# Re-loaded adjacency columns in regions of 1024, and four consecutive rows per partition

## The diff under test

The panels of A are read with four consecutive rows on each partition, `(n p q)` where it was `(n q p)`, so that x, h, y and the output rows move as one 2 KB piece per partition for plain blocks. The tiles of 128 columns of a plain block are then every fourth column, and TensorE transposes `even` with that step. The quad blocks are put together in pairs of adjacent blocks (regions of 1024 columns), whose squares are loaded at once, 256 columns (1 KB) per row where there were 128 (512 B); VectorE takes eight tiles of them, one after another, and there are two buffers of a whole region. `colsum` shrinks to two panels and is added up in `coltotal` each panel. The chunk buffers go: h is made in place in `acc2`, and y tiles are loaded into columns of `acc2` that have been projected (the last three into `even`). The blocks of the last panel are finished in another order. The loads of `even`, of the squares and of `odd` wait for the transposes, the VectorE transposes and the low halves that read the buffer last, where they waited for the products. ScalarE and VectorE loop over two panels. Arithmetic is unchanged apart from that.

```diff
+    PLAIN_REGIONS, QUAD_REGIONS = (0, 3, 4, 7), (1, 2, 5, 6)
+    REGION = 2 * BW
+    SPAN = REGION // Q
+    REGION_UNITS = 2 * PAIR
+    REGIONS = len(QUAD_REGIONS)
+    QUAD_TILES = TILES // 2
+    FINISHED_IN = {2: 0, 4: 2, 5: 1, 6: 4, 7: 3, 8: 6, 9: 5, 10: 8, 11: 7, 12: 10, 13: 9, 14: 12, 15: 11}
+    TAIL = (11, 13, 15)
...
-    adj_panels = adj.rearrange("(n q p) j -> n p q j", p=P, q=Q)
-    adj_squares = adj.rearrange("(n i r) j -> n r i j", i=BW // S, r=S)
+    assert sorted(FINISH_ORDER) == list(range(BLOCKS))
+    adj_panels = adj.rearrange("(n p q) j -> n p q j", p=P, q=Q)
+    adj_squares = adj.rearrange("(n b r q) j -> n r q b j", b=Q, r=S, q=Q)
...
+    def plain(c):
+        return c % 2 == 0
     def block_of(b):
         m = b // 2
-        return 2 * m + (b + m) % 2
-    def plain(c):
-        return c % 2 == 0
+        return 2 * (PLAIN_REGIONS if plain(b) else QUAD_REGIONS)[m // 2] + m % 2
+    def quad_rows(rows_of, c, a):
+        region, half = QUAD_REGIONS[c // Q], c // 2 % 2
+        return rows_of.rearrange("(g a m s) d -> g a s m d", a=Q, m=2 * Q, s=S)[region, a][:, Q * half:Q * half + Q, :]
+    def flat(tiles):
+        return tiles.rearrange("p q d -> p (q d)")
+    def place(c):
+        return Q * (c // 2) + (0 if plain(c) else QUAD_TILES)
...
-        colsum = sb("colsum", [P, TILES, PANELS])
-        rowsum = sb("rowsum", [P, Q, BLOCKS])
+        colsum = sb("colsum", [P, TILES, 2])
+        coltotal = sb("coltotal", [P, TILES])
+        rowsum = sb("rowsum", [P, 2, Q, BLOCKS])
         even = sb("even", [P, BUFS, Q, BW])
         odd = sb("odd", [P, BUFS, Q, BW])
-        squares = sb("squares", [P, BUFS, BW // S, P])
+        squares = sb("squares", [P, BUFS, BW // S, SPAN])
...
-        def chunk_buffer(c):
-            return c % 2 if c < BLOCKS - 1 else 0
-        def moves_before(c):
-            return sum(1 if plain(e) else Q for e in range(c) if chunk_buffer(e) == chunk_buffer(c) and e != BLOCKS - 2)
-        def as_tiles(b):
-            cols = acc2[:, BW * block_of(b):BW * block_of(b) + BW]
+        def chunk_tile(c):
+            if c == BLOCKS - 2:
+                return rows[:, :, :]
+            if c in TAIL:
+                return even[:, 0, TAIL.index(c), :].rearrange("p (q d) -> p q d", d=D)
+            return x_sb[:, place(c):place(c) + Q, :]
+        def y_sem(c):
+            return y_loaded[2 + TAIL.index(c) if c in TAIL else c % 2]
+        def moves_until(c):
+            return sum(1 if plain(e) else Q for e in range(c + 1) if y_sem(e) is y_sem(c))
+        def kept_tiles(b):
+            first = P * place(b)
             if plain(b):
-                return cols.rearrange("p (a m s) -> p a m s", a=Q, m=Q)
-            return cols.rearrange("p (m a s) -> p a m s", a=Q, m=Q)
-        def as_columns(bank):
-            return bank[:, :].rearrange("p (a m s) -> p a m s", a=Q, m=Q)
+                return acc2[:, first:first + BW]
+            half = b // 2 % 2
+            region = acc2[:, first - half * BW:first - half * BW + REGION].rearrange("p (m a s) -> p a m s", a=Q, s=S)
+            return region[:, 2 * half:2 * half + 2]
+        def as_kept(b, bank):
+            if plain(b):
+                return bank[:, :]
+            return bank[:, :].rearrange("p (a m s) -> p a m s", a=2, s=S)
...
+            def load_region(p, j):
+                wait(sp, col_t_done, HALF * p + 2 * Q * (j - 1))
+                first_col = REGION * QUAD_REGIONS[j]
+                for a in range(Q):
+                    quad = first_col + SPAN * a
+                    sp.dma_start(squares[S * a:S * a + S, j % BUFS].rearrange("p (q b) w -> p q b w", b=Q),
+                                 adj_squares[p][:, :, :, quad:quad + SPAN]).then_inc(squares_loaded[j % BUFS], 16)
             def load_pairs(p, buf):
                 for m in range(PAIRS):
                     slot = m % BUFS
-                    before = UNITS * p + PAIR * (m - BUFS)
                     plain_col, quad_col = BW * block_of(2 * m), BW * block_of(2 * m + 1)
-                    wait(sp, col_used, before + Q + 1)
+                    wait(sp, transposed, HALF * p + Q * (m - 1))
                     sp.dma_start(even[:, slot], adj_panels[p][:, :, plain_col:plain_col + BW]
                                  ).then_inc(even_loaded[slot], 16)
                     if first_panel(p) and m == 0:
                         load_x(1)
-                    wait(sp, col_used, before + PAIR - 1)
-                    for a in range(Q):
-                        quad = quad_col + P * a
-                        sp.dma_start(squares[S * a:S * a + S, slot], adj_squares[p][:, :, quad:quad + P]
-                                     ).then_inc(squares_loaded[slot], 16)
+                    if m % 2 == 0:
+                        load_region(p, m // 2)
                     if first_panel(p) and m < 2:
                         load_x(m + 2)
-                    wait(sp, col_used, before + PAIR)
+                    wait(sp, row_lo_done, UNITS * p + PAIR * (m - 1))
...
-                return nc.tensor.transpose(tr[k // 2 % 2][:, P * t:P * t + P], source[:, P * tile:P * tile + P],
-                                           ident[:, :])
+                return nc.tensor.transpose(tr[k // 2 % 2][:, P * t:P * t + P],
+                                           source.rearrange("p (k c) -> p c k", c=Q)[:, tile, :], ident[:, :])
...
+                tiles = acc2[:, P * place(c):P * place(c) + BW]
+                tiles = tiles.rearrange("p (k c) -> p c k", c=Q) if plain(c) else tiles.rearrange("p (c k) -> p c k", c=Q)
                 for q in range(Q):
...
+                if c in TAIL:
+                    act.wait_ge(transposed, HALF * LAST + Q * (PAIRS - 1))
+                    act.wait_ge(row_lo_done, UNITS * LAST + PAIR * (PAIRS - 2) + Q)
+                else:
+                    act.wait_ge(cols_projected, FINISH_ORDER.index(c) + 1)
+                act.wait_ge(y_stored, 16 * (LAST if block_of(c) == LAST - 1 else LAST - 1))
...
+                slot = j % BUFS
+                if k % REGION_UNITS == 1:
+                    dve.wait_ge(squares_loaded[slot], 16 * Q * (REGIONS // BUFS * p + j // BUFS + 1))
+                t = k % REGION_UNITS // 2
                 nc.vector.transpose(col_t[k // 2 % 2][:, :].rearrange("p (i s) -> p i s", s=S),
                                     squares[:, slot, :, S * t:S * t + S]).then_inc(col_t_done, 1)
```

More of the change, by code:

```diff
@@ L119, in gnn_layer_kernel @@
         hp_lo = sb("hp_lo", [P, 2, Q, D], F32R)
-        chunk = sb("chunk", [P, 2, Q, D])
         rows = sb("rows", [P, Q, D])
         out1_sb = sb("out1_sb", [P, BW])
[L123 to L128, removed]
+        mean_var = out1_sb[:, 0:2 * TILES].rearrange("p (t v) -> p t v", v=2)
+        var_eps = out1_sb[:, 2 * TILES:3 * TILES]
+        std = out1_sb[:, 3 * TILES:4 * TILES]
+        rstd = out1_sb[:, 4 * TILES:5 * TILES]
+        stats = out1_sb[:, 5 * TILES:5 * TILES + 12 * Q].rearrange("p (t v) -> p t v", v=6)
+        newton = out1_sb[:, 6 * TILES:6 * TILES + 4 * Q].rearrange("p (n t) -> p n t", n=2)
         row_deg, row_max, row_safe, row_rdeg = (sb(n, [P, Q]) for n in ("row_deg", "row_max", "row_safe", "row_rdeg"))
-        col_deg, col_max, col_safe, col_rdeg = (sb(n, [P, 2 * Q]) for n in ("col_deg", "col_max", "col_safe", "col_rdeg"))
+        col_max, col_safe, col_rdeg = (sb(n, [P, TILES]) for n in ("col_max", "col_safe", "col_rdeg"))
         x_sb = acc2[:, :].rearrange("p (t d) -> p t d", d=D)
@@ L148, in gnn_layer_kernel @@
         y_stored = sem("y_stored")
-        y_loaded = [sem("y_loaded0"), sem("y_loaded1")]
-        out_stored = [sem("out_stored0"), sem("out_stored1")]
+        y_loaded = [sem(f"y_loaded{n}") for n in range(5)]
+        out_stored = sem("out_stored")
         ident_zeroed = sem("ident_zeroed")
@@ L341, in project_chunk @@
             def project_chunk(c, bank=proj):
-                pe.wait_ge(acc2_added, BLOCKS * LAST + c + 1)
+                turn = FINISH_ORDER.index(c)
+                pe.wait_ge(acc2_added, BLOCKS * LAST + (c + 1 if plain(c) else Q * (c // Q) + Q))
                 pe.wait_ge(rows_added, LAST)
-                wait(pe, cols_added, min(c, BLOCKS - 2))
+                if bank is proj:
+                    wait(pe, cols_added, turn)
+                tiles = acc2[:, P * place(c):P * place(c) + BW]
+                tiles = tiles.rearrange("p (k c) -> p c k", c=Q) if plain(c) else tiles.rearrange("p (c k) -> p c k", c=Q)
                 for q in range(Q):
-                    t = Q * block_of(c) + q
-                    last = nc.tensor.matmul(bank[:, P * q:P * q + P], acc2[:, P * t:P * t + P], w_out_sb[:, :],
+                    last = nc.tensor.matmul(bank[:, P * q:P * q + P], tiles[:, q, :], w_out_sb[:, :],
                                             start=True, stop=True)
@@ L358, in multiply_units @@
                         project_panel(p - 1)
```

(122 more changed lines are left out.)

58 lines of the change are left out of this document (27 added, 31 removed).

## What the kernel has to compute

```python
h = jnp.maximum(_layernorm(x), 0.0)                    # x: 8192 x 128, fp32
deg_r = jnp.sum(A, axis=1, keepdims=True)              # A: 8192 x 8192, fp32, not symmetric
deg_c = jnp.sum(A.T, axis=1, keepdims=True)
out = x + (A / where(deg_r > 0, deg_r, 1)) @ h @ W_in  \
        + (A.T / where(deg_c > 0, deg_c, 1)) @ h @ W_out
```

## Where the time went without the edit

| what | before |
|---|---|
| median of 3 runs | 1825.23 us (1818.85 to 1830.37) |
| the profiled execution | 1835.36 us, span 1833.5 us |
| PE busy | 1721.9 us (94%) |
| PEld busy | 1367.6 us (75%) |
| DVE busy | 1295.5 us (71%) |
| ACT busy | 1304.1 us (71%) |
| POOL busy | 1305.8 us (71%) |
| moved by DMA | 442.00 MB in 481847 packets, mean 241 GB/s |
| packets under 2 KB | 350560 |
| granted TensorE clock, mean | 0.983 |

### One profiled run, no edit

One profiled execution on the slowest core, in us unless ns is written; L12 is line 12 of the kernel. 1 busy time (PEld: TensorE's weight loads), 2 busy tenths in 40 slices (PEclk: granted clock), 3 DMA queues, 4 the chain that ended last, 5 costly groups with the idle time before them and its releaser, 6 DMA issues.

```text
span 1833.5 us, 34619 instructions
## 1 busy us (share of the span) xinstructions
PE 1721.9 (94%) x8448; PEld 1367.6 (75%) x8448; DVE 1295.5 (71%) x2258; ACT 1304.1 (71%) x4152; POOL 1305.8 (71%) x1030
## 2 busy tenths in 40 slices
PE   4787999989999899999999999999999989999887
PEld 3565777878788787877878788787878868787776
DVE  7895666767777677776777677776777757777776
ACT  4575776767777677776777677776777767777554
POOL 3565777767777677776777677776777767777554
PEclk9998999999999999999999999999999999999999
DMA  9999999989999899998999899998999989999995
GB/s 238 246 261 216 248 243 230 265 204 264 254 248 256 212 266 234 265 249 217 257 242 263 209 261 245 248 256 210 264 242 262 244 207 263 238 267 252 232 229 135
DMA packets 481847, 442.00 MB, mean 241 GB/s; under 512 B 16480, under 2 KB 350560, under 8 KB 481632
## 3 DMA queue, kind: packets, MB, share of 16 engines
q1 hardware_dynamic: 447840, 423.16, 93.7%
q10 hardware_dynamic: 33792, 16.39, 3.5%
HBM read 422.97 MB, written 16.52 MB: 240 GB/s over the span
## 4 chain that ended last, share of the span: by engine, by line
POOL 63%; issue 27%; DVE 4%; PE 2%; SPq 2%; DMA 1%; POOLq 1%; ACT 0%; DVEq 0%
POOL row_lo L309 63%; DMA squares<-in_adj 1%; DVE col_lo L748 1%; POOLq L308 1%; DVE col_t L731 1%; DVE chunk L612 1%; SPq L233 1%; DVE stats L574 0%; DVE newton L600 0%; SPq L270 0%; DVE newton L598 0%; PE out L402 0%; PE out L403 0%; PE out L404 0%; DVE h_lo L620 0%
## 5 line engine op out<-in xcount | busy, mean ns | idle before, releaser
L309 POOL TENSOR_TENSOR row_lo<-even,row_hi 128x512 fp32r<-128x512 f32 x512 | 658.3, 1296 | 260.0 <-ACT row_hi L503 259.4
L309 POOL TENSOR_TENSOR row_lo<-odd,row_hi 128x512 fp32r<-128x512 f32 x512 | 656.2, 1292 | 256.4 <-ACT row_hi L503 256.2
L323 PE MATMUL tr<-ident,even 128*128 128x128 f32 x2048 | 560.9, 274 | 39.5 <-DMA even<-in_adj 20.9
L514 ACT ACTIVATE col_hi<-tr 128x512 fp32r<-128x512 f32 x512 | 305.9, 597 | 376.2 <-PE tr L323 375.3
L748 DVE TENSOR_TENSOR col_lo<-tr,col_hi 128x512 fp32r<-128x512 f32 x512 | 352.8, 689 | 251.3 <-ACT col_hi L514 233.7
L748 DVE TENSOR_TENSOR col_lo<-col_t,col_hi 128x512 fp32r<-128x512 f32 x512 | 353.2, 690 | 235.3 <-ACT col_hi L514 235.3
L402 PE MATMUL out<-col_hi,h_hi 128*128 128x512 f32 x1024 | 451.3, 441 | 34.0 <-DVE col_lo L748 32.0
L404 PE MATMUL out<-col_hi,h_lo 128*128 128x512 f32 x1024 | 408.0, 398 | 0.0
L403 PE MATMUL out<-col_lo,h_hi 128*128 128x512 f32 x1024 | 405.2, 396 | 0.0
L731 DVE STREAM_TRANSPOSE col_t<-squares 128x512 f32<-128x512 f32 x512 | 366.8, 716 | 39.8 <-DMA squares<-in_adj 39.8
L503 ACT ACTIVATE row_hi<-even 128x512 fp32r<-128x512 f32 x512 | 320.2, 625 | 43.6 <-PE out2b L387 19.7
(11 more groups left out here) (69 smaller groups left out, 1695.4 us busy)
## 6 DMA issues: line engine op xcount, KB each, us to landing
even<-in_adj SPq DMA_DIRECT2D x128, 1024.0 KB, 5.8
squares<-in_adj SPq DMA_DIRECT2D x512, 256.0 KB, 5.4
odd<-in_adj SPq DMA_DIRECT2D x128, 1024.0 KB, 8.5
rows<-in_x ACTq DMA_DIRECT2D x16, 256.0 KB, 5.5
hp_hi<-h_hi_rows SPq DMA_DIRECT2D x15, 256.0 KB, 8.4
hp_lo<-h_lo_rows SPq DMA_DIRECT2D x15, 256.0 KB, 8.7
y_rows<-rows ACTq DMA_DIRECT2D x15, 256.0 KB, 5.7
acc<-in_x SPq DMA_DIRECT2D x8, 256.0 KB, 6.6
```

Source lines behind the costliest of these rows:

```text
L309: nc.gpsimd.tensor_tensor(row_lo[:, k % RING, :], row_tile(k), row_hi[:, k % RING, :].bitcast(F32), ALU.subtract).then_inc(row_lo_done, 1)
L323: return nc.tensor.transpose(tr[k // 2 % 2][:, P * t:P * t + P], source[:, P * tile:P * tile + P], ident[:, :])
L514: nc.scalar.activation(col_hi[:, slot, :], source, ACT.Copy, accum_out=colsum[:, Q * c + tile, bass.ds(p, 1)]).then_inc(col_hi_done, 1)
```

## Forecast, written ahead of the run

It took TensorE to set the pace in the middle and transfers to bound the first panel; 1825 - 45 - 5 was given as about 1777, taken as 1782 us since waits overlap, range 1735 to 1865.

## Measured

New time over old: 1.0265, so slower.

| | before | changed |
|---|---|---|
| median | 1822.08 us (4 runs) | 1872.99 us (1864.42 to 1876.41, 4 runs) |
| ratio | | 1.0265, 95% interval 1.0213 to 1.0317 |
| a second series, on the chip of the last experiment | 1825.27 us | 1867.07 us, ratio 1.0231 (1.0181 to 1.0280) |
| span of the profiled execution | 1833.5 us | 1862.6 us |
| from the copy of out1 at the start of the last panel to the last one | 138.1 us | 180.8 us |

The profiled execution of before (1835.4 us) was slower than each of its other runs, that of the changed kernel the fastest of its four; so their spans differ by 29 us and the medians by 51. What made that execution of before 12 us longer than its median is not known, so small gains read between the two traces are not gains of the medians.

A forecast was written before the change was run, and what follows sets the result against it.

The forecast's parts named there:

- y loaded into spent columns "ahead of its use": In the tail, y is loaded into spent columns ahead of its use: 5 us gained.
- The 45 us of transfers: Waits of VectorE for squares and TensorE for a plain block, 60.7 us: fewer pieces and earlier loads remove about 45.
- the middle: Middle of the span: TensorE sets the pace, mostly busy 12 of 12 us; DMA share 0.98, almost nothing in reserve.
- the stretch from 60 to 180 us: First panel: bound by transfers, with TensorE busy 93.5 of 120 us and DMA share 1.07 and 1.04.
- The feared rival: TensorE transposes' four-element weight step: doubled load, half showing, adds 145 us, about 1925 us; slower by over 1%: chance 0.20.

The follow-up runs named there:

- the last experiment: The changed kernel with VectorE's finish, column degrees and y load one unit earlier, y still in spent columns: 1853.42 us, ratio 1.0135.

## Afterwards

### Why the prediction was wrong: the last panel's hand-over was never looked at, and the waits for transfers were not worth their length

**The main cause.** The prediction took the last panel as improved: y loaded into spent columns "ahead of its use", 5 us gained. That step failed, because it looked at the y loads alone and not at the other thing that the change moves there. The last panel grew from 138.1 to 180.8 us. TensorE projects a finished chunk into the one `proj` bank, and VectorE empties the bank when it finishes the chunk, at the fourth unit of a block. Before, the next projection stood at the first unit of the block after that, one unit behind the finish. The change moved it to the third unit of the same block, one unit ahead of the finish in program order, so TensorE stands still until VectorE is more than one unit ahead of it. TensorE waited for the finish 11 times, 41.9 us together, with the transposes that feed ScalarE, and through it VectorE and GpSimd, queued behind the projection. With the y tiles loaded early and the projection where the change put it, the kernel took 1863.8 us; with the projection alone then moved two units later, 1818.5 us. The kernel before with nothing but that earlier projection went from 1823.7 to 1852.2 us. With the projection left early, y left in spent columns, and VectorE's finish and its y load one unit earlier, the changed kernel took 1853.4 us instead of 1867.1, and the wait was 27.2 us instead of 43.7.

**What the prediction had seen was there, but small.** In the kernel before, ScalarE stopped at its own y loads and output stores, a y load waiting until an older output was stored, 30.7 us in 11 places of the last panel, and TensorE waited 14.0 us for GpSimd behind these stops. In the changed kernel the first is 0.7 us and the second is gone. With y loaded early and the projection late, the last panel took 134 us against 138 in the two traces: about the 5 us of the prediction, by a mechanism that it did not name.

**The clock made it dearer.** Over the last panel the mean granted clock was 0.88 where it had been 0.95. TensorE's clock has two levels, 1.2 and 2.4 GHz, so 0.88 means about 2 x 0.12 x 181 = 43 us at the lower one, against 2 x 0.05 x 138 = 14 us before. After a pause of 3.8 us the transposes came 0.64 us apart instead of 0.35. With the projection moved later the waits were 1.1 us and the clock 1.00 through the panel. Of the 43 us that the panel grew, TensorE's idle time makes 27.5 and its longer busy time 15.5, in which the slow stretches and the longer projections lie together.

**The 45 us of transfers did not come.** The prediction said that smaller waits for squares and plain blocks would give back about 45 of 60.7 us. The size was wrong. The transfers did get cheaper: the main queue's packets took 82.9% of the span and not 93.7%, and in panels 1 to 14 the DMA share fell from 0.99 to 0.89. But these panels took 1509 us instead of 1515, at 246 GB/s instead of 245, since TensorE was busy nearly all the time and set the pace, as the prediction itself said of the middle. A DMA share of 0.99 did not mean that transfers bound these panels. The wait for squares was even longer, 59.3 us for 39.8, and little time was lost by it. TensorE's 20.9 us of waits for plain blocks all lay in panel 0, and 11.9 of them stayed. With y loaded early and the projection late, all that is left of the change is worth 1823.7 - 1818.5 = 5 us by the medians, ratio 0.9966 (0.9949 to 0.9983). The traces show some 6 us in panel 0, 6 in panels 1 to 14 and 4 in the last, but the traced execution of before was 12 us above its median.

**The first panel was not bound by transfers alone.** The prediction read the stretch from 60 to 180 us as such, from a DMA share of 1.07 and 1.04. The row of its first half also had VectorE, which makes h there, busy for 55.63 of 60 us; after the change it is 59.90 of 60, with the DMA share at 0.96. Panel 0 took 149.6 us instead of 156.0, and TensorE's wait in it for VectorE's low halves stayed: 28.4 us before, 30.4 after. A row with two engines near full can have two bounds, and lifting one pays only up to the other.

**The feared rival was real and small.** The prediction priced the step of four elements in the transposes' weight loads at 145 us, if half of a doubled load showed. The load went from 142 to 201 ns, but the spacing of the transposes only from 344 to 349 ns; reading adjacent columns instead gave 1863.8 us against 1873.0 and 1867.1 in the two series of the changed kernel, and 5 us in panels 1 to 14. The Trainium skill, in "Advanced Engine Details and Errata", section "SBUF Cachelines", says that SBUF has lines of 16 bytes and that an access pattern that meets a new line with every element pays a penalty. The trace agrees on the load itself (every fourth fp32 column: 201 ns for 142), and shows that the 512-column products between the transposes hide nearly all of it. Where no such products stand between, it shows: the eight matmuls of a projection took 2.10 us with the step and 1.05 us without, at the full clock. The prediction did not list these.

**Slips in its sums.** 1825 - 45 - 5 is 1775 and not 1777, 2048 x 0.07 us is 143 and not 145, and 1782 + 145 is 1927 and not 1925. Nothing hangs on them.

**What is open.** The kernel with y loaded early is 3 to 9 us faster than the changed kernel, inside the scatter. The early projection cost 28.6 us in the kernel before and 45.4 us in the changed one with y loaded early. Part of the difference is that the kernel before was already idle for 15.1 us of that panel, and the early projection added 18.7 us of idle time there and 30.7 us in the other; the rest goes with the granted clock (0.94 and 0.83 over the last panel), and what drew it down further was not tried. Whether the later projection is enough by itself, with y in spent columns, was not tried either.

### What to carry to other kernels

When a change moves a step of a pipeline, write down for each shared buffer at which unit one engine frees it and at which unit the other fills it again. If the fill stands ahead of the freeing in program order, the filling engine must stop until the other has run ahead, and everything that it feeds stops with it. Here the fill one unit behind the freeing left 1.1 us of waits, and one unit ahead of it 37.4 us. And price a transfer only by the idle time of the engine that sets the pace in that stretch; neither a busy DMA queue nor a wait on an engine with slack is time to be won.

### What the runs showed of the hardware that was not expected

A tiny VectorE instruction can take seven times as long when GpSimd is at work. `col_max`, 128x4, takes 170 ns at the least and 1180 ns at the most in the changed kernel. At 1713.04 it took 1.17 us and ended at 1714.21, 0.03 us after a GpSimd subtraction that ran from 1712.90 to 1714.18. The next small instruction, `col_safe`, took 1.18 us from 1714.24 and ended at 1715.42, just after the next GpSimd subtraction (1714.14 to 1715.40):

```profile
1712.90 1.28 POOL L345 TENSOR_TENSOR row_lo<-odd,row_hi 128x512 fp32r<-128x512 f32 x1 [0.68 <-ACT row_hi L542]
...
1714.14 1.26 POOL L345 TENSOR_TENSOR row_lo<-even,row_hi 128x512 fp32r<-128x512 f32 x1
```

That is 1.0 us more for each, 2 us of VectorE's time on the way to the finish that TensorE waited 3.81 us for. It is no accident of one place: of the 16 `col_max` of that trace, the 7 that began inside a GpSimd subtraction all ended 0.02 to 0.03 us after it and took 1158 to 1180 ns, and the 9 that met none took 170 to 172 ns. The Trainium skill, in "Trainium Architecture — The Big Picture", section "What this means for kernel authors", says that VectorE and GpSimd share a port pair to SBUF, and that it is held exclusively, not split. The trace agrees for `col_max` and `col_safe`, but not every VectorE instruction is held: the 32x32 transposes, which read SBUF and write PSUM, took 717 ns in the median also where they lay wholly inside a GpSimd subtraction, and the small sum of `coltotal`, which began before the first subtraction, took 0.15 us.

Over the last panel ScalarE and GpSimd were busy for the same 79 to 80 us in every variant, while the panel around them ran from 134 to 189 us.
